# A decoder layer on one core: the prologue spread over the self-attention, gates on GpSimd, and another order of statements

## The chip, the cores and the metric

One core of a Trainium2 chip runs the whole layer in one launch. The metric is the device time of one execution in microseconds (us); the median of three runs stands for a kernel.

## What is computed

The input x has 128 sequences of 64 tokens of 128 numbers; a context `ctx` has the same shape. The reference, cut to what matters:

```python
qkv = x @ (sigma / spectral_norm(W_qkv) * W_qkv)      # 16 heads of 8
x1  = layernorm(x + (causal_softmax(q k^T / sqrt(8)) v) @ W_proj_scaled)
xn, ln = layernorm(ctx), layernorm(x1)                 # 16 heads of 64
out = softmax(mask(q(ln) kv(concat(xn, ln)))) v @ Wout
x2  = layernorm(x1 + layernorm(out))
s   = x2 @ Wq @ keys          # product keys, 8 heads: best of x keys, best of y keys
e   = index of the expert (top 1 of each head), gate = relu(best_x + best_y)
h   = gelu(x2 @ W_in + sum_e gate * (x2 . in_a[e]) * in_b[e])
y   = h @ W_out + sum_e gate * (h . out_a[e]) * out_b[e]
result = layernorm(x2 + y)
```

## The kernel before

Everything is float32, and the work goes in 64 pairs of sequences: 128 tokens fill the 128 partitions. There are three blocks, each with one instruction stream per engine and a barrier after it.

**Prologue** (lines 139 to 286). SP loads the weights. GpSimd makes the constants and sets the two `rows` buffers to zero (L193). VectorE and TensorE work out the spectral norms (`norm_a` ... `norm_c`) and VectorE scales `w_self` (L225 to L229). TensorE multiplies pairs of weights into fold A (query and key), B (value and output) and G (expert query and keys): four groups of four products each (L278), copied by ScalarE (L253) and VectorE (L234). The product that spreads the norms over the partitions (L285) is queued behind the first group of all three folds.

**Self-attention** (`self_attention`, lines 294 to 632). A loop over pairs, in which each engine handles the stage of another pair in the same step: SP loads xqk_t (L367), x_t (L374) and x_row (L380), in this order of its queue; TensorE runs turn, scores with the projection, qkv, values; ScalarE runs spread, q_copy, copy_heads, exps, v_copy, turn_copy (L474); VectorE tops, residual, shift, sum_heads, invert; GpSimd the layernorm's end and normalise (L555). The result of pair t is X[:, t, :], in on-chip memory.

**Cross-attention and experts** (`cross_attention_and_experts`, lines 635 to 1516). A pair's way goes through some seven steps: kv_in is loaded (context from memory, x from X; L804, L806), normalised (L1209, L1218, L1094 to L1100, L957, L1108, L1111), transposed (`inputs_turn`, L822), multiplied with fold A (L839), scored (L855), put through exp (L1007) and scaled (by GpSimd L1143 and ScalarE L1016 in turn), transposed (L865), multiplied with kv (L873) and fold B into y (L882). VectorE takes the moments of y (L1225) and frees its bank with o_row (L1234); `inputs_turn` of the next pair writes the same bank. x2 goes to the similarities (L891), the best keys (L1268, L1302, L1312), the index (L1331) and the gates (L1323, L1334, L1342, L1351), 8 gathers from the table (L1155), and the sums over experts on VectorE (L1371, L1390, L1401, L1434).

What sets the order: each engine's `step(s)` is a list written by hand, and `s.at(d)` names the pair that a statement works on. Semaphores tie the engines together; a statement that waits holds up all that stands behind it in its engine's list. Buffers are double (slot = pair mod 2); SP loads the kv_in of pair s+2 in the step in which it stores the result of pair s-5.

## Time and profile before

| | us |
|---|---|
| median of 3 runs (1803.85 to 1807.0) | 1804.81 |
| the profiled execution | 1806.86 |
| its span in the trace | 1805.1 |
| busy: TensorE, VectorE | 1690.8 (94%), 1671.6 (93%) |
| busy: ScalarE, GpSimd | 1534.7 (85%), 1256.3 (70%) |
| prologue | 0 to 32 |
| self-attention | 32 to 335 |
| cross-attention and experts | 335 to 1805 |

A line of the timeline has the start, the duration, the engine, the line of the kernel, the operation with output and inputs, and in brackets how long the engine was idle before it and what released it. PE is TensorE, PEld its weight loads, DVE VectorE, ACT ScalarE, POOL GpSimd, SPq the DMA queue of SyncE. A float32 product appears as two instructions. Durations of neighbours on an engine overlap a little, since instructions are pipelined. "L822" is line 822.

### The profile page before, as it was taken

What the parts mean: (1) busy time and instruction counts of PE and PEld (TensorE: products, weight loads), DVE (VectorE), ACT (ScalarE), POOL (GpSimd) and SP (SyncE); (2) the same over time, 40 slices, a digit from 0 to 9 for tenths busy, and PEclk for the clock granted to TensorE, in tenths of its full rate; (3) what the DMA queues carried; (4) which work ended last, traced back from release to release, by engine and by line L of the source; (5) the groups of instructions that cost most, each with busy time, mean ns of one, the idle gap of its engine ahead of it and who ended that gap; (6) DMA issues with size and microseconds to landing.
All of it is one profiled execution on the core that took longest, in us unless ns stands there. A gap on an engine that the chain in (4) does not pass through costs nothing.

```text
span 1805.1 us, 49416 instructions
## 1 busy us (share of the span) xinstructions
PE 1690.8 (94%) x13738; PEld 1302.6 (72%) x13738; DVE 1671.6 (93%) x7268; ACT 1534.7 (85%) x4806; POOL 1256.3 (70%) x2011
## 2 busy tenths in 40 slices
PE   4999999599999999999999999999999999999961
PEld 3677777477777777777777777777777777777730
DVE  4999999337999999999999999999999999999997
ACT  1888888388999999999999999999999999999932
POOL 3677777436777777777777777777777777777662
PEclk8999999799999999999999999999999999999975
DMA  4222222001111111111111111111111111111010
GB/s 117 55 65 62 61 62 63 21 8 28 26 28 31 28 25 26 40 33 32 28 33 33 35 32 32 30 32 33 32 30 32 35 32 29 30 35 27 22 24 17
DMA packets 131555, 65.07 MB, mean 36 GB/s; under 512 B 75392, under 2 KB 122880, under 8 KB 131284
## 3 DMA queue, kind: packets, MB, share of 16 engines
q1 hardware_dynamic: 90324, 34.13, 7.4%
q0 software_dynamic: 40960, 27.78, 6.2%
q8 instruction: 115, 1.88, 0.4%
q14 instruction: 156, 1.28, 0.2%
HBM read 227.03 MB, written 4.19 MB: 128 GB/s over the span
## 4 chain that ended last, share of the span: by engine, by line
PE 57%; DVE 12%; issue 5%; ACT 5%; SPq 1%; DMA 1%; POOL 1%; DVEq 0%; ACTq 0%; POOLq 0%
PE bank L839 11%; PE bank L891 9%; PE bank L873 9%; PE bank L855 9%; PE bank L882 9%; PE bank L865 5%; DVE prod L1401 2%; DVE bank L1390 2%; DVE key_y L1312 1%; PE bank L917 1%; DVE bank L1434 1%; PE bank L850 1%; PE bank L822 1%; PE bank L900 1%; ACT xprobs L1007 1%
## 5 line engine op out<-in xcount | busy, mean ns | idle before, releaser
L1155 POOL DMA_INDIRECT rows<-in_table,index x512 | 525.9, 1027 | 205.2 <-issue 138.9
L1007 ACT ACTIVATE xprobs<-bank,ntop 128x128 f32<-128x128 f32 x1024 | 357.0, 361 | 0.0
L855 PEld LDWEIGHTS bank<-kv_t,xq_t 128*128 128x128 f32 x2048 | 250.5, 193 | 61.6 <-issue 60.6
L839 PEld LDWEIGHTS bank<-kv_t,fold_a 128*128 128x128 f32 x2048 | 251.3, 194 | 41.7 <-ACT kv_t L986 39.7
L891 PE MATMUL bank<-fold_g,ex_t 128*128 128x512 f32 x512 | 269.4, 608 | 10.4 <-DVE row_hit L1276 5.6
L839 PE MATMUL bank<-kv_t,fold_a 128*128 128x128 f32 x2048 | 277.0, 279 | 1.8 <-ACT xq_t L997 1.3
L855 PE MATMUL bank<-kv_t,xq_t 128*128 128x128 f32 x2048 | 272.1, 276 | 0.0
L873 PE MATMUL bank<-xprobs_t,kv 128*128 128x512 f32 x512 | 264.6, 599 | 0.0
L1390 DVE SCALAR_TENSOR_TENSOR bank<-rows,lin_g,bank 128x256 f32<-128x256 f32 x512 | 246.1, 481 | 0.4
L882 PE MATMUL bank<-fold_b,z_t 128*128 128x128 f32 x2048 | 239.3, 275 | 0.7 <-ACT z_t L1033 0.7
L882 PEld LDWEIGHTS bank<-fold_b,z_t 128*128 128x128 f32 x2048 | 233.8, 192 | 1.5 <-ACT z_t L1033 1.5
L1007 ACT ACTIVATION_READ_ACCUMULATOR xprobs<-bank,ntop 128x1 f32 x1024 | 208.3, 203 | 0.0
L1401 DVE CUSTOM_DVE_ANT_0 prod<-act_h,rows 128x256 f32<-128x256 f32 x512 | 191.1, 420 | 2.2 <-ACT act_h L1044 0.2
L1193 DVE TENSOR_REDUCE ntop<-bank 128x4 f32<-128x512 f32 x256 | 173.7, 678 | 18.7 <-PE bank L855 18.6
L997 ACT ACTIVATE xq_t<-bank 128x512 f32<-128x512 f32 x256 | 149.6, 584 | 41.5 <-PE bank L839 41.5
L555 POOL TENSOR_TENSOR probs<-probs,inv 128x1024 f32<-128x1024 f32 x64 | 121.7, 1902 | 83.6 <-DVE inv L622 83.6
L1434 DVE SCALAR_TENSOR_TENSOR bank<-rows,lout_g,bank 128x128 f32<-128x128 f32 x512 | 176.1, 344 | 1.1
L865 PEld LDWEIGHTS bank<-ident,xprobs 128*128 128x128 f32 x1024 | 123.9, 141 | 67.2 <-issue 35.2
L1143 POOL TENSOR_TENSOR xprobs<-xprobs,xinv 128x512 f32<-128x512 f32 x128 | 133.0, 1039 | 54.4 <-DVE xinv L1201 47.7
L1016 ACT ACTIVATE xprobs<-xprobs,xinv 128x128 f32<-128x128 f32 x512 | 161.9, 389 | 0.0
L1033 ACT ACTIVATE z_t<-bank 128x512 f32<-128x512 f32 x256 | 150.6, 588 | 4.8 <-PE bank L873 4.7
L865 PE MATMUL bank<-ident,xprobs 128*128 128x128 f32 x1024 | 153.8, 273 | 0.4 <-ACT xprobs L1016 0.4
(161 smaller groups left out, 3795.0 us busy)
## 6 DMA issues: line engine op xcount, KB each, us to landing
x_t<-in_xT SPq DMA_DIRECT2D x128, 64.0 KB, 2.1
rows<-in_table,index POOLq DMA_INDIRECT x512, 2.8
xqk_t<-in_xT SPq DMA_DIRECT2D x64, 64.0 KB, 2.1
x_row<-in_x SPq DMA_DIRECT2D x64, 64.0 KB, 2.3
kv_in<-in_ctx SPq DMA_DIRECT2D x128, 32.0 KB, 2.1
kv_in<-X SPq DMA_DIRECT2D x128, 32.0 KB, 1.9
result<-result SPq DMA_DIRECT2D x64, 64.0 KB, 1.5
factors<-in_wq_t SPq DMA_DIRECT2D x1, 512.0 KB, 4.5
```

The source lines that it names most:

```text
L839: last = nc.tensor.matmul(q_ps[:, h * P:(h + 1) * P], fold_a[:, 4 * c + h, :], x_tokens, start=True, stop=True)
L855: last = nc.tensor.matmul(ps[:, i, :], q_t[n.slot][:, b, h:h + 2, :].rearrange("p h q -> p (h q)"), kv_t[n.slot][:, b, :], start=False, st ...
L865: last = nc.tensor.transpose(turned_ps[:, i * P:(i + 1) * P], probs[u % 2][:, i, :], ident[:, :])
L873: nc.tensor.matmul(z_ps, kv[n.slot][:, u % 2, :], probs_t[u % 2][:, :], start=True, stop=True).then_inc(z_done, 1)
L882: last = nc.tensor.matmul(y_ps, z_t[n.slot][:, h, :, :].rearrange("p b q -> p (b q)"), fold_b[:, h, :], start=(h == 0), stop=(h == HEADS - 1))
L891: nc.tensor.matmul(sims_ps, x_t[n.slot][:, :], fold_g[:, 4 * c:4 * c + 4, :].rearrange("p h k -> p (h k)"), start=True, stop=True).then_in ...
L1007: nc.scalar.activation(probs[u % 2][:, i, :], scores_ps[u % 2][:, i * P:(i + 1) * P], ACT.Exp, bias=ntop[u % 2][:, i:i + 1], accum_out=tot ...
L1155: nc.gpsimd.indirect_dma_start(out=rows[n.slot][:, h, :], out_offset=None, in_=table, in_offset=bass.IndirectOffsetOnAxis(ap=index[n.slot] ...
L1193: nc.vector.tensor_reduce(ntop[u % 2][:, :], scores_ps[u % 2].rearrange("p (i k) -> p i k", i=4), AX_X, ALU.max, negate=True).then_inc(top ...
L1390: nc.vector.scalar_tensor_tensor(hid_ps[:, 0:FFN], weights, lin_g[:, h:h + 1], hid_ps[:, 0:FFN], ALU.mult, ALU.add).then_inc(hidden_step, 1)
L1401: nc.vector.tensor_tensor_reduce(prod[:, h, :], act_h[:, :], rows[n.slot][:, h, A_OUT:A_OUT + FFN], 1.0, 0.0, ALU.mult, ALU.add, lout[:, h ...
L1434: nc.vector.scalar_tensor_tensor(e_resid[n.slot][:, :] if h == FH else out_ps[:, 0:DIM], weights, lout_g[:, h:h + 1], out_ps[:, 0:DIM], AL ...
```

## The change

The prologue's block is gone; its statements stand at the head of the self-attention's streams or between its steps.

- Ahead of the self-attention's loop: the constants, the norms, and fold A, now as two rounds of eight products, each with one 1024-column copy by ScalarE. SP loads only the factors of fold A before the loop. The product that spreads the norms stands between the two rounds. GpSimd sets `v_blocks` to zero before the norms' pow, and `rows` after `self_ready`.
- Inside the loop SP issues, after x_row and before the next xqk_t, the gains and the other weights (steps 6 to 8: 384, 259 and 384 KB), eight pieces of `kv_gb` by DMA instead of by VectorE copies (steps 10 to 17, 32 KB each), the four kv_in loads of pairs 0 and 1 (steps 14 to 21, 32 KB each), and the factors of folds B and G in 16 pieces of 128 KB (steps 22 to 37).
- Folds B and G are made in four rounds in the last steps of the self-attention, in the TensorE stream behind the projection, in the ScalarE stream behind copy_heads.
- The moments, scales, normalisation and gain of kv for pairs 0 and 1 are made in the self-attention (VectorE steps 24 and 36, GpSimd 34 and 46, ScalarE 34 and 46, GpSimd 40 and 52). The cross-attention skips them (`KV_AHEAD = 2`).
- The gates move from VectorE (part of route_1 and route_2, route_3, route_4) to GpSimd (`gates`, five operations); VectorE keeps one reduction (`gate_last`). best_x and best_y become double, and the two waits on gate_sum_done are one pair looser.
- The lists of the cross-attention are written with other offsets and in another order. Set against `scores` of the same pair, the offsets of all stages are as before; the order within a step is what differs. The lists of before are those of the kernel above.

The diff, cut to its core (moved statements that are unchanged, and the old lists, are left out):

```diff
+KV_AHEAD = 2
...
+            def factor_part(t, i):
+                w = (wq_t, wk_t, wv_t, wout, ffn_wq, keys_t)[t]
+                sp.dma_start(factors[:, t, 2 * i:2 * i + 2, :],
+                             w.rearrange("(c p) d -> p c d", p=P)[:, 2 * i:2 * i + 2, :]).then_inc(fold_in[t // 2], 16)
...
+                if 6 <= s.t < 9:
+                    weights(s.t)
+                if 10 <= s.t < 18:
+                    kv_gain_part(s.t - 10)
+                if 14 <= s.t < 22:
+                    kv_load((s.t - 14) // 4, (s.t - 14) % 4)
+                if 22 <= s.t < 38:
+                    factor_part(2 + (s.t - 22) // 4, (s.t - 22) % 4)
             steps(step)
+            sp.wait_ge(weights_in, 12 * 16)
...
+            def folds(kind, half, banks):
+                for k in range(8):
+                    own, c = slice(XH * (k % 2), XH * (k % 2) + XH), 4 * half + k // 2
+                    last = nc.tensor.matmul(banks[:, k % 2, k // 2, :], factors[own, 2 * kind, c, :],
+                                            factors[own, 2 * kind + 1, c, :], start=True, stop=True)
+                last.then_inc(fold_done, 1)
+            pe.wait_ge(fold_in[0], 2 * 16)
+            folds(0, 0, fold_ps[1])
+            pe.wait_ge(norm_c, 2)
+            pe.wait_ge(norm_sq, 2)
+            pe.wait_ge(consts_ready, 3)
+            nc.tensor.matmul(bank[:, 1, 0:2], ones_row[:, :], c_row[:, :], start=True, stop=True).then_inc(norm_cb, 1)
+            folds(0, 1, fold_ps[2])
+            pe.wait_ge(fold_copied, 2)
+            pe.wait_ge(self_ready, 3)
+            pe.wait_ge(const_step, CONSTS)
...
                     nc.tensor.matmul(projected_ps, heads_out_t[:, :], w_self[:, 3 * DIM:4 * DIM],
                                      start=True, stop=True).then_inc(projected, 1)
+                f = n.t - PAIRS
+                if 0 <= f < 4:
+                    pe.wait_ge(shifted, PAIRS)
+                    pe.wait_ge(fold_copied, 2 + f)
+                    pe.wait_ge(fold_in[1 + f // 2], 8 * 16)
+                    folds(1 + f // 2, f % 2, fold_ps[0])
...
+            def fold_copy(count, kind, half, banks):
+                act.wait_ge(fold_done, count + 1)
+                nc.scalar.activation((fold_a, fold_b, fold_g)[kind][:, 8 * half:8 * half + 8, :]
+                                     .rearrange("p (c e) d -> p e c d", e=2), banks, ACT.Copy,
+                                     scale=XH ** -0.5 if kind == 0 else 1.0).then_inc(fold_copied, 1)
+            for half in range(2):
+                fold_copy(half, 0, half, fold_ps[1 + half])
+            def late_fold_copy(n):
+                f = n.t - PAIRS
+                if 0 <= f < 4:
+                    fold_copy(2 + f, 1 + f // 2, f % 2, fold_ps[0])
...
                 spread(s.at(2))
                 q_copy(s.at(2))
                 copy_heads(s.at(-2))
+                late_fold_copy(s.at(2))
                 exps(s.at(1))
                 v_copy(s)
                 turn_copy(s.at(-1))
+                if s.t in (34, 46):
+                    kv_norm((s.t - 34) // 12)
             steps(step)
...
+            for p in range(2):
+                nc.gpsimd.memset(v_blocks[p][:, :, :, :, :].rearrange("p a b c d -> p (a b c d)"), 0.0).then_inc(zeroed, 1)
+            pool.wait_ge(norm_sq, 4)
+            nc.gpsimd.tensor_tensor(norms_p[:, :], norms[:, :], powers[:, :], ALU.pow).then_inc(norm_pow, 1)
+            pool.wait_ge(self_ready, 3)
+            for p in range(2):
+                nc.gpsimd.memset(rows[p][:, :, :].rearrange("p h c -> p (h c)"), 0.0).then_inc(rows_zeroed, 1)
...
                 scale(s.at(-7))
                 norm(s.at(-7))
                 normalise(s.at(-3))
+                if s.t in (34, 46):
+                    kv_scales((s.t - 34) // 12)
+                if s.t in (40, 52):
+                    kv_affine((s.t - 40) // 12)
...
                 sum_heads(s.at(4))
                 invert(s.at(4))
+                if s.t in (24, 36):
+                    kv_moments((s.t - 24) // 12)
...
             def step(s):
...
+                turn(s.at(-3), 0)
+                output(s.at(-4))
+                scores(s.at(-3), 3)
+                turn(s.at(-3), 1)
+                inputs_turn(s.at(-2), s.at(-5))
+                values(s.at(-3), 0)
+                queries(s.at(-2), 0)
+                similarities(s.at(-5), 0)
+                turn(s.at(-3), 2)
+                queries(s.at(-2), 1)
+                values(s.at(-3), 1)
+                similarities(s.at(-5), 1)
+                scores(s.at(-2), 0)
+                queries(s.at(-2), 2)
+                similarities(s.at(-5), 2)
+                expert_turn(s.at(-7))
+                scores(s.at(-2), 1)
+                expert_hidden(s.at(-6))
+                values(s.at(-3), 2)
+                turn(s.at(-3), 3)
+                expert_out(s.at(-7))
+                similarities(s.at(-5), 3)
+                queries(s.at(-2), 3)
+                values(s.at(-3), 3)
+                scores(s.at(-2), 2)
...
+                z_copy(s.at(-2), 3)
+                exps(s.at(-1), 1)
+                turn_copy(s.at(-1), 0)
+                result_norm(s.at(-7))
+                out_norm(s.at(-3))
+                scale(s.at(-1), 1)
+                exps(s.at(-1), 2)
+                inputs_copy(s.at(-1), s, s.at(-3))
+                turn_copy(s.at(-1), 1)
+                z_copy(s.at(-1), 0)
+                q_copy(s, 0)
+                exps(s.at(-1), 3)
+                q_copy(s, 1)
+                turn_copy(s.at(-1), 2)
+                gelu(s.at(-5))
+                z_copy(s.at(-1), 1)
+                scale(s.at(-1), 3)
+                q_copy(s, 2)
+                act_copy(s.at(-5))
+                exps(s, 0)
+                z_copy(s.at(-1), 2)
+                turn_copy(s.at(-1), 3)
+                q_copy(s, 3)
+                kv_norm(s.at(1))
...
+            def gates(n):
+                if not n.real():
+                    return
+                pool.wait_ge(tops_y_done, 2 * (n.t + 1))
+                wait(pool, gate_out_done, n.t)
+                nc.gpsimd.tensor_tensor(gate_sum[:, :], best_x[n.slot][:, :], best_y[n.slot][:, :], ALU.add).then_inc(gate_sum_done, 1)
+                wait(pool, lout_g_done, n.t - 1)
+                pool.wait_ge(index_done, n.t + 1)
+                nc.gpsimd.tensor_scalar(gate_in[:, :], index[n.slot][:, :], float(LAST) - 0.5, None,
+                                        ALU.is_le).then_inc(gate_in_done, 1)
+                pool.wait_ge(gate_sum_done, n.t + 1)
+                nc.gpsimd.tensor_scalar(gate_all[:, :], gate_sum[:, :], 0.0, None, ALU.max).then_inc(gate_all_done, 1)
+                pool.wait_ge(gate_in_done, n.t + 1)
+                pool.wait_ge(gate_all_done, n.t + 1)
+                nc.gpsimd.tensor_tensor(gate[n.slot][:, 0:FH], gate_in[:, :], gate_all[:, :], ALU.mult).then_inc(gate_picked, 1)
+                pool.wait_ge(gate_picked, n.t + 1)
+                wait(pool, gate_done, n.t)
+                nc.gpsimd.tensor_tensor(gate_out[:, :], gate_all[:, :], gate[n.slot][:, 0:FH],
+                                        ALU.subtract).then_inc(gate_out_done, 1)
...
+                out_scale(s.at(-4), 0)
+                scale(s.at(-3), 2)
+                gather(s.at(-6), (0, 1, 2))
+                gather(s.at(-6), (3, 4, 5))
+                gather(s.at(-6), (6, 7))
+                kv_scales(s.at(-1))
+                scale(s.at(-2), 0)
+                gates(s.at(-6))
+                result_scale(s.at(-8))
+                out_scale(s.at(-4), 1)
+                bias_x(s.at(-3))
+                kv_affine(s.at(-1))
...
-                wait(dve, gate_sum_done, n.t)
-                nc.vector.tensor_reduce(best_x[:, 4 * c:4 * c + 4], sims_of(c), AX_X, ALU.max).then_inc(best_done, 1)
+                wait(dve, gate_sum_done, n.t - 1)
+                nc.vector.tensor_reduce(best_x[n.slot][:, 4 * c:4 * c + 4], sims_of(c), AX_X, ALU.max).then_inc(best_done, 1)
...
                 dve.wait_ge(row_code_done, n.t + 1)
+                wait(dve, index_done, n.t)
                 nc.vector.tensor_scalar(row_base[:, :], row_code[:, :], -float(KEYS), float(XROWS * KEYS),
                                         ALU.mult, ALU.add).then_inc(row_base_done, 1)
-                dve.wait_ge(tops_y_done, 2 * (n.t + 1))
-                nc.vector.tensor_tensor(gate_sum[:, :], best_x[:, :], best_y[:, :], ALU.add).then_inc(gate_sum_done, 1)
             def route_2(n):
                 if not n.real():
                 dve.wait_ge(sims_read, 4 * (n.t + 1))
                 dve.wait_ge(row_base_done, n.t + 1)
                 wait(dve, gathered[n.slot], 16 * FH * n.turn)
+                wait(dve, gate_picked, n.t - 1)
                 nc.vector.tensor_tensor(index[n.slot][:, :], row_base[:, :], key_y[:, :, 0], ALU.add).then_inc(index_done, 1)
-                dve.wait_ge(gate_sum_done, n.t + 1)
-                wait(dve, gate_done, 2 * n.t)
-                nc.vector.tensor_scalar(gate_all[:, :], gate_sum[:, :], 0.0, None, ALU.max).then_inc(gate_all_done, 1)
-            def route_3(n):
-                if not n.real():
-                    return
-                dve.wait_ge(index_done, n.t + 1)
-                dve.wait_ge(gate_all_done, n.t + 1)
+            def gate_last(n):
+                if not n.real():
+                    return
+                dve.wait_ge(gate_out_done, n.t + 1)
                 wait(dve, lout_g_done, n.t - 1)
-                nc.vector.scalar_tensor_tensor(gate[n.slot][:, 0:FH], index[n.slot][:, :], float(LAST) - 0.5,
-                                               gate_all[:, :], ALU.is_le, ALU.mult).then_inc(gate_done, 1)
-            def route_4(n):
-                if not n.real():
-                    return
-                dve.wait_ge(index_done, n.t + 1)
-                dve.wait_ge(gate_all_done, n.t + 1)
-                wait(dve, lout_g_done, n.t - 1)
-                nc.vector.scalar_tensor_tensor(gate_out[:, :], index[n.slot][:, :], float(LAST) - 0.5, gate_all[:, :],
-                                               ALU.is_gt, ALU.mult,
-                                               accum_out=gate[n.slot][:, FH:EXP]).then_inc(gate_done, 1)
+                nc.vector.tensor_reduce(gate[n.slot][:, FH:EXP], gate_out[:, :], AX_X, ALU.add).then_inc(gate_done, 1)
...
+                louts(s.at(-7), (4, 5))
+                key_places(s.at(-5), 2)
+                louts(s.at(-7), (6, 7))
+                lout_last(s.at(-7))
+                resid_start(s.at(-7))
+                row_codes(s.at(-5))
+                lout_gates(s.at(-7))
+                invert(s.at(-2), 0)
+                result_aggregate(s.at(-8))
+                tops(s.at(-2), 1)
+                key_tops(s.at(-5), 3)
+                row_codes_end(s.at(-5))
+                resid_sum(s.at(-7), 0)
+                route_1(s.at(-5))
+                key_places(s.at(-5), 3)
+                resid_sum(s.at(-7), 1)
+                route_2(s.at(-5))
+                out_aggregate_2(s.at(-4))
+                resid_sum(s.at(-7), 2)
+                gate_last(s.at(-6))
+                lins(s.at(-6), (0, 1, 2))
+                resid_sum(s.at(-7), 3)
+                lins(s.at(-6), (3, 4))
+                lins(s.at(-6), (5,))
+                invert(s.at(-2), 1)
+                lins(s.at(-6), (6,))
+                lins(s.at(-6), (7,))
+                lin_last(s.at(-6))
+                resid_sum(s.at(-7), 4)
+                tops(s.at(-2), 2)
+                lin_gates(s.at(-6))
+                out_moments(s.at(-3))
+                hidden_sum(s.at(-6), 0)
+                out_gain(s.at(-3))
+                tops(s.at(-2), 3)
+                invert(s.at(-2), 2)
+                hidden_sum(s.at(-6), 1)
+                resid_sum(s.at(-7), 5)
+                hidden_sum(s.at(-6), 2)
+                resid_sum(s.at(-7), 6)
+                hidden_sum(s.at(-6), 3)
+                resid_sum(s.at(-7), 7)
+                hidden_sum(s.at(-6), 4)
+                row_best(s.at(-4), 0)
+                kv_moments(s)
+                hidden_sum(s.at(-6), 5)
+                row_hits(s.at(-4), 0)
+                hidden_sum(s.at(-6), 6)
+                out_add(s.at(-3))
+                hidden_sum(s.at(-6), 7)
+                invert(s.at(-2), 3)
+                resid_sum(s.at(-7), 8)
+                hidden_sum(s.at(-6), 8)
+                row_best(s.at(-4), 1)
+                kv_moments_end(s)
+                result_moments(s.at(-7))
+                row_hits(s.at(-4), 1)
+                louts(s.at(-6), (0, 1))
+                out_moments_2(s.at(-3))
+                louts(s.at(-6), (2, 3))
+                tops(s.at(-1), 0)
+                key_tops(s.at(-4), 2)
```

## Rows read from the trace of the kernel before

**Rows 1.** Busy times of two stretches: us, engines' busy (instructions), TensorE clock, DMA share, GB/s.
```profile
12.00:16.00 4.00, 1.23 (x8) 0.93 (x8) 0.00 (x0) 0.00 (x0) 4.00 (x1) 1.00 1.18 306
1000.00:1200.00 200.00, 199.26 (x1320) 155.38 (x1320) 198.48 (x974) 184.55 (x599) 147.86 (x229) 1.00 0.12 32
```

**Rows 2.** Timeline of one steady pair: start us, duration us, engine, line, operation.
```profile
998.80 0.41 PE L822 MATMUL bank<-ident,kv 128*128 128x128 f32 x2
...
1002.29 0.68 DVE L1268 TENSOR_REDUCE best_x<-bank 128x4 f32<-128x512 f32 x1
...
1019.00 0.30 DVE L1225 BATCH_NORM_STATS2 o_stats<-bank 128x6 f32<-128x128 f32 x1
...
1019.21 0.47 DVE L1390 SCALAR_TENSOR_TENSOR bank<-rows,lin_g,bank 128x256 f32<-128x256 f32 x1
...
1019.80 0.35 DVE L1234 SCALAR_TENSOR_TENSOR o_row<-bank,o_mv,gb 128x128 f32<-128x128 f32 x1
...
1020.30 0.41 PE L822 MATMUL bank<-ident,kv 128*128 128x128 f32 x2
```

**Rows 3.** VectorE's L1225 between 600 and 1600 us.
```profile
L1225 DVE BATCH_NORM_STATS2 o_stats<-bank x46: 273/299/300, 609.1 to 1580.7; 128x6 f32<-128x128 f32 x46
```

**Rows 4.** Timeline of the prologue and the first self-attention matmul.
```profile
9.15 0.93 PEld L278 LDWEIGHTS bank<-factors 64*128 64x128 f32 x8 [1.10 <-DMA factors<-in_wk_t]
...
11.50 10.36 POOL L193 MEMSET rows<- 128x6144 f32 x2
...
17.49 0.58 PE L285 MATMUL bank<-c_row,ones_row 1*128 1x2 f32 x2
...
18.30 3.64 DVE L225 TENSOR_SCALAR w_self<-w_self,c_all 128x128 f32<-128x128 f32 x1
...
34.17 1.23 PE L433 MATMUL bank<-xqk_t,w_self 128*128 128x128 f32 x4 [4.99 <-DMA xqk_t<-in_xT]
```

**Rows 5.** Timeline of the end of the self-attention: a turn_copy and the last values.
```profile
322.30 1.02 ACT L474 ACTIVATE probs_t<-bank 128x1024 f32<-128x1024 f32 x1
...
329.93 0.65 PE L453 MATMUL bank<-probs_t,v_blocks 128*32 128x64 f32 x32 [0.89 <-ACT probs_t L474]
```

**Rows 6.** Timeline of a self-attention pair: an xqk_t load and its use.
```profile
306.32 0.43 SPq L367 DMA_DIRECT2D xqk_t<-in_xT  x1
...
309.37 0.68 PE L433 MATMUL bank<-xqk_t,w_self 128*128 128x128 f32 x4
```

**Rows 7.** Waits between 60 and 300 us: us in total, times, longest.
```profile
PE bank L433 <- DMA xqk_t<-in_xT: 3.8, 6, 0.9
```

**Rows 8.** Chain of waits at the seam: start us, us, what.
```profile
335.25 0.56 SPq L804
...
339.05 0.50 DVE kv_stats L1209 x2
...
341.27 0.89 ACT kv_hat L957 x2
...
343.81 0.70 PE bank L822 x2
```

**Rows 9.** VectorE's groups between 600 and 1600 us: busy us, mean ns, idle before.
```profile
L1351 DVE SCALAR_TENSOR_TENSOR gate_out<-index,gate_all 128x8 f32<-128x8 uint32 x47 | 10.1, 214 | 0.0
L1334 DVE TENSOR_SCALAR gate_all<-gate_sum 128x8 f32<-128x8 f32 x46 | 7.6, 166 | 0.0
```

**Rows 10.** Timeline of the tail: key_tops, index, the last group's first lins.
```profile
1763.13 0.69 DVE L1302 TENSOR_REDUCE best_y<-bank 128x4 f32<-128x512 f32 x1 [0.43 <-PE bank L891]
...
1769.87 0.17 DVE L1331 TENSOR_TENSOR index<-row_base,key_y 128x8 uint32<-128x8 f32 x1
...
1782.71 0.29 DVE L1371 CUSTOM_DVE_ANT_0 prod<-bank,rows 128x128 f32<-128x128 f32 x1 [3.11 <-DMA rows<-in_table,index]
```

**Rows 11.** Timeline: VectorE and GpSimd side by side.
```profile
1014.37 0.29 DVE L1286 TENSOR_TENSOR row_rev<-row_hit,rev_row 128x128 f32<-128x128 f32 x1
1014.38 0.68 POOL L1167 TENSOR_TENSOR e_rstd<-e_eps,mhalf 128x1 f32<-128x1 f32 x1
```

564 lines of the change are left out of this document (230 added, 334 removed).

## The prediction

> **What bounds the kernel now.** I read the busy times by stage first, then the timeline of one steady pair of the cross-attention, then the start, the waits of the self-attention, the seam between the stages, and the end.
>
> In the steady stretch TensorE is busy 199.26 of 200 us and VectorE 198.48 [rows 1]: two engines are full, and the question is which one sets the pair. TensorE starts one pair's `inputs_turn` at 998.80 and the next at 1020.30 [rows 2], 21.50 us, with nothing idle between: I take this as TensorE's own floor. The first and last of 46 `out_moments` are (1580.7 - 609.1) / 45 = 21.59 us apart [rows 3], so some pairs lose about 0.4 us. The chain that can lose them goes through VectorE: `y` must be finished before L1225 starts (1019.00), o_row follows (1019.80 + 0.35), and only then may TensorE transpose the next inputs (1020.30) [rows 2]. VectorE has some 0.1 us in hand there; whatever makes it later lengthens the pair.
>
> **The start.** The prologue is a block of its own. VectorE's first weight scaling, at 18.30, lasts 3.64 us beside GpSimd's two memsets of `rows` (10.36 us from 11.50). It comes that late because the matmul that spreads the norms (17.49) is queued behind folds that wait for their loads. The first self-attention matmul is at 34.17 [rows 4]. After the change only fold A is made ahead. The norms are ready at about 11.9 as now: GpSimd's pow has the `v_blocks` memsets ahead of it, some 0.9 us at the rate of the `rows` memsets (1,024 of 12,288 columns), and they end before its input is there. Eight folds take twice the 0.93 of a group of four [rows 4], from 9.15 to 11.1. The spread runs at 12.0, the second eight to 14.3, and their copy, 1024 columns like the one of 1.02 us [rows 5], ends at 15.5. The scaling, with no memset beside it, and the twenty constants are done by then. First matmul at 15.5 instead of 34.17: **-18.7 us**, ends -16 and -20. The memset now lies at 13.8 to 24.2, beside the first pairs; GpSimd's first work there comes some 13 us after the first matmul, which covers it (uncovered it would cost up to its 10.4). TensorE also no longer pauses between two blocks; what its clock then grants no row of before shows. Its first pairs ran some 3 us longer than steady ones would, so between 0 and -3 us; I take **-1.5**.
>
> **The self-attention, with guests.** Its steady pairs take 4.36 us. SP issues x_row, then the next xqk_t (306.32); TensorE uses it at 309.37 [rows 6]. A load lands 2.1 us after its issue, so 0.9 us is in hand, and six times the load was already late, by 3.8 us in all [rows 7]. The change puts more DMAs between x_row and xqk_t, all on SP's queue. One issue takes 0.56 us [rows 8]; at the 306 GB/s of the prologue [rows 1] 128 KB occupies the DMA engines 0.45 us.
> - Three steps with the large constants (384, 259, 384 KB): 0.5 to 0.9 of issue and 0.9 to 1.3 of transfer, less 0.9: 1.0 each, 3.1 us.
> - Eight `kv_gb` pieces and eight kv_in loads of 32 KB. Where both fall in one step (four times): 2 x (0.6 + 0.12) - 0.9 = 0.54, 2.2 in all; alone they are covered.
> - Sixteen factor pieces: 0.55 + 0.45 - 0.9 = 0.1 each, 1.6.
> - With the slack gone late landings bite more: 6 of 64 were late, so 3 of the 27 crowded steps by a further 0.9: 2.4.
>
> Together **+9.3 us**, ends 0 (all hides) and 18 (each twice as late).
>
> The two early key inputs put 0.50 of statistics and 0.3 of aggregation on VectorE and 0.89 on ScalarE, twice [rows 8], and 2.6 on GpSimd. ScalarE and VectorE are near the loop's bound, GpSimd has a fifth of the pair free: 2 x (0.8 + 0.89) = 3.4, less a bit of idle, **+3**; ends 0 and 5. No engine waits for another here: producer and consumer are several steps apart.
>
> **The end of the self-attention.** Folds B and G, four rounds of eight matmuls and a 1024-column copy, move there. ScalarE's queue runs copy_heads, fold copy, v_copy, turn_copy; TensorE's runs projection, folds, values. The fold copy waits for this step's folds, turn_copy is queued behind it, and values waits for turn_copy. So three pairs (61, 62, 63) are each pushed by 1.8 us of folds, 1.02 of copy and 0.4 of handoffs, 9.7 us; from turn_copy at 322.30 to the last values at 329.93 [rows 5] hardly any of it finds idle time on the chain: **+9.8 us**, ends 3 and 13. The fourth round lies beside the last residual and norm.
>
> **The seam.** In the chain of waits the first kv load is issued at 335.25, statistics at 339.05, normalisation at 341.27, and TensorE starts at 343.81 [rows 8]. Afterwards pairs 0 and 1 have their kv before the seam and TensorE starts at once: **-8.5 us**, ends -7.5 and -9.
>
> **The steady pair.** VectorE loses route_3, route_4, gate_all and gate_sum (0.16 to 0.21 us each [rows 9]) and gains one reduction of eight columns. Starts come about 0.08 before ends (L1225 lasts 0.30, its follower starts 0.21 later [rows 2]), so some 0.4 us of its 21.5 goes. TensorE's work is unchanged, its floor stays 21.50. The order matters through one loop: first similarities, row_best, ... out_moments, o_row, inputs_turn, similarities again. VectorE's part lasts from 1002.29 to 1019.00 [rows 2], 16.7 us. In the new order it gains kv_moments, kv_moments_end, out_add, route_1 and route_2 (0.4 + 0.18 + 0.26 + 0.14) and gate_last (0.1), and loses two resid_sum (0.26 each), route_3 and route_4 (0.28 together): +0.3, 17.0. The similarities end 3.2 us into the pair and y at 20.2, and 17.0 fits exactly. So VectorE waits a little at row_best and is on time at out_moments. I expect 21.53 a pair against 21.59, over 59 full pairs **-4 us**. Ends: all at the floor, -5.5; or the loop 0.3 longer, +14.
>
> GpSimd gets five small operations, some 1.4 us with handoffs, queued ahead of result_scale, out_scale and kv_affine. kv_affine then ends some 0.7 us before inputs_turn; the result comes 2 us later, and with it SP's next kv loads, but kv_moments is 3.5 us later in VectorE's order. expert_out follows act_copy by 0.2 us. I cost these at nothing; the cover is thin everywhere.
>
> **The tail.** From the last key_tops (1763.13) to index (1769.87) are 6.7 us. In the new order row_codes_end, route_1, key_places and route_2 follow almost directly: 2.2 us. The last gathers start 4.5 us earlier, and VectorE, which waited for them until 1782.71, idled 3.1 us there [rows 10]: **-3.5 us**, ends 0 and -5.
>
> **Sum:** -18.7 - 1.5 + 9.3 + 3 + 9.8 - 8.5 - 4 - 3.5 = -14.1 us. The profiled execution took 1806.86 (span 1805.1), which gives 1792.8; it stood 2.05 above the median of 1804.81, so 1791 as a median. About 0.2% (3.6 us) is what a measurement of this kernel can tell from no change.
>
> **Rivals.**
> 1. The guests are nearly free (for: loads in flight overlap, the drain has idle ScalarE time; against: six late loads already). Half of their 22 us goes: 1780. Chance 0.14.
> 2. The guests cost more: twice the load delay (9 more) and the drain at its end (3 more): 1803, no difference. Against: SP idles for much of each pair. 0.07.
> 3. Slower: the VectorE loop decides, from the point where its part passes 17.0 us; each 0.1 more is 6 us. If every pair took 21.95, as the late ones do now, 59 x 0.42 = 25: 1816. For it: no slack on either side of the loop; against: VectorE's total falls. 0.11.
> 4. GpSimd's gates hold VectorE back for their own length: five of 0.19 us are 0.95, less the 0.35 freed, over 59 pairs 35 us: 1826. Against: L1286, which reads two SBUF tensors, took 0.29 us, its usual length, while GpSimd ran L1167 [rows 11]. 0.04. The Trainium skill, "SBUF — State Buffer", section "SBUF: two separate sides", states that VectorE and GpSimd share a port pair under an exclusive lock, also for a VectorE operation with two SBUF inputs beside a GpSimd one that reads SBUF. By that rule the sum would be this rival's; by the row it is the forecast's.
>
> That the change does what it says can be read in the code: no rival there.
>
> The forecast has 0.64. Faster: 0.64 + 0.14 = 0.78; same 0.07; slower 0.11 + 0.04 = 0.15. The range runs from 1777 (rival 1 with every pair at the floor) to 1808; about 0.05 lies below and 0.13 above.
>
> **What would show it.** First self-attention matmul near 15.5; the seam 2 us later than now (335.25 - 18.7 - 1.5 + 9.3 + 3 + 9.8 = 337.2) with TensorE starting within 0.5 us of it; the rows of values after turn_copy pushed apart by 3 us a pair; L1225's successors 21.5 us apart; index 2.2 us behind the last key_tops. The forecast is wrong if those starts lie 21.8 or more apart, or if the self-attention with its guests is not longer than now.

## The result and the profile after

The changed kernel takes 1798.43 us (median of 8 runs, 1793.77 to 1800.79), the kernel before 1806.51 (8 runs): a ratio of 0.9956, 95% interval 0.9944 to 0.9967. That is 8.1 us faster, where the forecast's sum was 14.1. The profiled execution has a span of 1799.1 us and took 1800.79, the slowest of its eight; span against span the gain is 6.0 us. I cut both profiles at the same four events:

| stretch, us | before | after | difference | forecast |
|---|---|---|---|---|
| to the first self-attention matmul | 34.17 | 16.13 | -18.0 | -18.7 |
| from there to the last tops | 284.0 | 294.3 | +10.3 | -1.5 + 9.3 + 3 |
| last tops to TensorE's first cross-attention matmul | 25.6 | 26.8 | +1.2 | +9.8 - 8.5 |
| first to last `inputs_turn` (63 pairs) | 1346.1 | 1349.2 | +3.2 | -4 |
| from there to the end | 115.2 | 112.6 | -2.6 | -3.5 |

Four of the five stretches came out within 1 us of the sum. The steady pairs did not: they got longer instead of shorter, by 7 us against the forecast.

**The start**, timeline of the kernel after (start us, duration us, engine, line, operation). The scaling, 3.64 us beside the memset [rows 4], now takes 0.35 and less, and the second copy of fold A is what the first projection waits for.

```profile
12.42 0.58 PE L335 MATMUL bank<-c_row,ones_row 1*128 1x2 f32 x2 [1.14 <-DVE c_row L642]
12.93 2.08 PE L326 MATMUL bank<-factors 64*128 64x128 f32 x16
...
13.44 0.35 DVE L648 TENSOR_SCALAR w_self<-w_self,c_all 128x256 f32<-128x256 f32 x1
...
16.13 1.22 PE L395 MATMUL bank<-xqk_t,w_self 128*128 128x128 f32 x4 [1.12 <-ACT fold_a L484]
```

**The self-attention**, TensorE's waits from 16 to 337 us (us in total, times, longest). The 3.8 us in 6 times of late xqk_t [rows 7] became 13.9 in 19, +10.1.

```profile
PE bank L395 <- DMA xqk_t<-in_xT: 13.9, 19, 1.7
PE bank L415 <- ACT probs_t L442: 5.0, 4, 2.6
PE bank L400 <- ACT v_blocks L469: 2.9, 2, 2.7
```

**Its end**, timeline of ScalarE and TensorE. ScalarE idles 3.60 us until the folds are done, copies them, and only then makes the v_copy and the turn_copy that TensorE's values (L415) have waited 2.62 us for. The eight turns take 1.97 us instead of 1.09.

```profile
322.77 1.02 ACT L484 ACTIVATE fold_b<-bank 128x1024 f32<-128x1024 f32 x1 [3.60 <-PE bank L326]
323.69 0.55 ACT L469 ACTIVATE v_blocks<-bank 64x128 f32<-64x128 f32 x2
324.27 1.02 ACT L442 ACTIVATE probs_t<-bank 128x1024 f32<-128x1024 f32 x1
```
```profile
325.35 0.96 PE L415 MATMUL bank<-probs_t,v_blocks 128*32 128x64 f32 x32 [2.62 <-ACT probs_t L442]
326.24 1.97 PE L379 MATMUL bank<-ident,probs 128*128 128x128 f32 x8
```

Windows of this stretch: busy us of each engine with its instructions, then TensorE's granted clock as a share of 2.4 GHz, then DMA share and GB/s. TensorE has holes of up to 2.7 us here, and its clock falls to its lower level, 1.2 GHz: means of 0.72, 0.62 and 0.53 are 56%, 76% and 94% of a window at that level.

```profile
320.00:330.00 10.00, 7.27 (x80) 6.27 (x78) 1.53 (x6) 2.81 (x6) 3.45 (x14) 0.72 0.03 9
330.00:340.00 10.00, 5.78 (x59) 4.69 (x60) 0.76 (x3) 3.57 (x5) 2.53 (x8) 0.62 0.04 9
340.00:350.00 10.00, 8.53 (x42) 7.91 (x41) 0.83 (x3) 3.19 (x11) 0.00 (x0) 0.53 0.07 19
```

**The seam**, chain of waits: TensorE is released at 337.22 and starts 0.04 later, where 8.56 us lay before [rows 8].

```profile
337.22 0.04 issue
337.26 0.68 PE bank L909 x2
```

**A steady pair.** The starts of `inputs_turn` are mostly of three kinds now: 21.53 us apart (20 of the last 55 intervals), 21.61 (23), and every fourteenth pair 22.32 (4); the other eight lie between 21.58 and 21.91. Before they were 21.50, with slips of 0.1 to 0.56. First VectorE in a pair of 21.53 (it starts at 1231.91), then the same four instructions in one of 21.61 (start 1361.97):

```profile
1247.02 0.16 DVE L1430 TENSOR_SCALAR row_base<-row_code 128x8 f32<-128x8 f32 x1
...
1251.41 0.68 DVE L1302 TENSOR_REDUCE ntop<-bank 128x4 f32<-128x512 f32 x1
1252.01 0.15 DVE L1474 TENSOR_TENSOR lin_g<-bank,gate 128x9 f32<-128x9 f32 x1
1252.14 0.30 DVE L1334 BATCH_NORM_STATS2 o_stats<-bank 128x6 f32<-128x128 f32 x1
...
1377.07 0.32 DVE L1430 TENSOR_SCALAR row_base<-row_code 128x8 f32<-128x8 f32 x1
...
1381.62 0.68 DVE L1302 TENSOR_REDUCE ntop<-bank 128x4 f32<-128x512 f32 x1
1382.22 0.15 DVE L1474 TENSOR_TENSOR lin_g<-bank,gate 128x9 f32<-128x9 f32 x1
1382.29 0.28 DVE L1334 BATCH_NORM_STATS2 o_stats<-bank 128x6 f32<-128x128 f32 x1
```

Counted from the start of their pair both lists agree to 0.02 us up to L1430, at 15.11. There the second loses 0.15, and `out_moments` (L1334), at 20.23 in the first, comes at 20.32. In the first it had waited 0.06 us for `y`; in the second it is VectorE that is late. GpSimd beside it, in a pair of 22.32 and in the pair of 21.61, and VectorE's row_base in the pair of 22.32:

```profile
1333.09 1.04 POOL L1230 TENSOR_TENSOR xprobs<-xprobs,xinv 128x512 f32<-128x512 f32 x1
...
1376.32 1.04 POOL L1230 TENSOR_TENSOR xprobs<-xprobs,xinv 128x512 f32<-128x512 f32 x1
```
```profile
1333.23 0.93 DVE L1430 TENSOR_SCALAR row_base<-row_code 128x8 f32<-128x8 f32 x1
```

GpSimd's multiplication ends at 1377.36, row_base at 1377.39; in the other pair 1334.13 and 1334.16. This instruction of 0.16 us, when it starts inside the multiplication, ends with it, be that 0.16 or 0.77 us later than it would. The Trainium skill, "SBUF — State Buffer", section "SBUF: two separate sides", states that GpSimd and some VectorE instructions (those of a two-port mode, and those with two SBUF inputs beside a GpSimd operation that reads SBUF) take a shared port pair exclusively, the first one for its whole length. For row_base the trace agrees, though it does not say in which mode row_base ran. The forecast had set this rule aside on two rows [rows 11], and they could not bear it: VectorE had begun 0.01 us ahead of GpSimd there, and GpSimd's operation was a power on one column. The same trace of the kernel before has rows that do bear on it, with a VectorE instruction of two SBUF inputs that starts inside the multiplication:

```profile
732.88 1.04 POOL L1143 TENSOR_TENSOR xprobs<-xprobs,xinv 128x512 f32<-128x512 f32 x1
...
733.24 0.70 DVE L1351 SCALAR_TENSOR_TENSOR gate_out<-index,gate_all 128x8 f32<-128x8 uint32 x1
```

L1351 usually takes 0.16 us, and here it ends 0.02 us behind GpSimd. Its mean of 214 ns in [rows 9], against a median of 160, was the mark of it. So the kernel before had a held instruction too, route_4; the change took that one away and brought another under the multiplication.

**The lateness comes back to its start.** In the pair of 21.61, set against the one of 21.53, GpSimd's first multiplication starts 0.33 us later (1.01 us into the pair instead of 0.68), ScalarE's out_norm 0.48 later (19.23 instead of 18.75), and the next pair's first xinv 0.40 later, which is 0.33 counted from the next start. TensorE's instructions agree within 0.02 us up to the next `inputs_turn`. With GpSimd late, its second multiplication starts at 14.36 instead of 13.89 and reaches over row_base. Row_base is held in 29 of the last 55 pairs, and none of these is shorter than 21.60; of the 26 others 20 are 21.52 to 21.54.

GpSimd's own waits from 500 to 1700 us, after and before. It used to wait 143.9 us for VectorE (2.6 a pair), now 39.7 (0.7 a pair).

```profile
POOL xprobs L1230 <- DVE xinv L1310: 27.7, 55, 0.7
POOL o_eps L1209 <- DVE o_mv L1341: 12.0, 27, 0.5
```
```profile
POOL o_eps L1122 <- DVE o_mv L1232: 85.9, 56, 1.7
POOL rows L1155 <- DVE index L1331: 49.9, 56, 1.5
POOL xprobs L1143 <- DVE xinv L1201: 8.1, 48, 0.5
```

**The tail.** The last key_tops and its index are 2.4 us apart where it was 6.7 [rows 10], and no lins wait for the last gathers any more.

```profile
1760.00 0.69 DVE L1411 TENSOR_REDUCE best_y<-bank 128x4 f32<-128x512 f32 x1 [0.23 <-PE bank L978]
...
1762.44 0.17 DVE L1440 TENSOR_TENSOR index<-row_base,key_y 128x8 uint32<-128x8 f32 x1
```

### The profile page after: what moved, and what is told of

Same layout as the page of the kernel before. It is cut to its first block, busy times and chain, and to the rows that moved or that the text cites. A ratio compares the mean times of both kernels' runs of the same rounds, so it can differ in the third digit from the quotient of the medians.

```text
span 1799.1 us, 49787 instructions
## 1 busy us (share of the span) xinstructions
PE 1698.5 (94%) x13738; PEld 1308.5 (73%) x13738; DVE 1647.9 (92%) x6993; ACT 1543.7 (86%) x4808; POOL 1343.8 (75%) x2333
## 4 chain that ended last, share of the span: by engine, by line
PE 63%; DVE 8%; issue 5%; POOL 4%; ACT 1%; DVEq 0%; POOLq 0%; ACTq 0%
PE bank L926 11%; PE bank L978 11%; PE bank L942 10%; PE bank L960 10%; PE bank L969 10%; PE bank L952 5%; POOL rows L1263 2%; PE bank L1004 1%; DVE bank L1484 1%; PE bank L937 1%; PE bank L987 1%; PE bank L909 1%; DVE key_y L1421 1%; DVE prod L1495 1%; DVE bank L1528 1%
## 5 line engine op out<-in xcount | busy, mean ns | idle before, releaser
L1263 POOL DMA_INDIRECT rows<-in_table,index x512 | 538.4, 1052 | 155.0 <-issue 151.1
L926 PEld LDWEIGHTS bank<-kv_t,fold_a 128*128 128x128 f32 x2048 | 256.1, 193 | 71.2 <-ACT kv_t L1073 40.0
L978 PE MATMUL bank<-fold_g,ex_t 128*128 128x512 f32 x512 | 273.9, 617 | 10.6 <-DVE row_hit L1385 8.5
```

Source lines behind the costliest of these rows:

```text
L926: last = nc.tensor.matmul(q_ps[:, h * P:(h + 1) * P], fold_a[:, 4 * c + h, :], x_tokens, start=True, stop=True)
L978: nc.tensor.matmul(sims_ps, x_t[n.slot][:, :], fold_g[:, 4 * c:4 * c + 4, :].rearrange("p h k -> p (h k)"), start=True, stop=True).then_in ...
L1263: nc.gpsimd.indirect_dma_start(out=rows[n.slot][:, h, :], out_offset=None, in_=table, in_offset=bass.IndirectOffsetOnAxis(ap=index[n.slot] ...
```

## The experiments

All of them edit the changed kernel unless said otherwise; "pairs" is the stretch from the first to the last `inputs_turn`, 1349.2 in it. Medians are of 4 to 11 runs; two kernels are compared here by their medians, whose runs scatter by 3 us or so either way, and by the stretches of their profiles, of which each kernel has one.

**The same kernel again.**

> The changed kernel once more, unchanged, as the level for the three beside it. If its time is set by the same things each time, its pairs of the cross-attention start 21.53 or 21.61 us apart with some four of 22.3, its self-attention has about 14 us of late key and query inputs, and its median lies within 3 us of 1798.4. If the 1793.8 to 1800.8 of its eight runs come from one stage, this profile shows which: either the late inputs (the self-attention longer or shorter) or the share of pairs at 21.61.

Measured: 1799.55 (1796.44 to 1801.89). Pairs 1349.9; 56 of the 63 intervals are the same within 0.02 us, and one of the four slips is 22.76. Late xqk_t 13.8 us in 17 times; the first matmul is at 16.8 instead of 16.1. One part of the spread is the self-attention: in the eight profiles here whose self-attention runs the same code up to the last tops, it lasts 290.8 to 294.3 us, with 11.8 to 13.9 of late xqk_t, and the rest is 279.0 to 280.8. A difference of 3 us in this stretch shows little by itself.

**row_base out of SBUF.**

```
-        row_base = sb("row_base", [P, FH])
+        row_base = bank[:, 6, FFN + 24:FFN + 24 + FH]
```

> row_base is written to a free piece of PSUM instead of SBUF; the order of every engine stays. Theory A (one VectorE instruction, row_base, is held until GpSimd's 1.04 us multiplication of xprobs ends, and what it loses reaches o_row and TensorE): row_base lasts its 0.16 us in every pair, the pairs at 21.61 go to 21.53, the four of 22.3 shrink to 21.6 or less, and the kernel is 3 to 5 us faster than the changed kernel. Rival B (what lasts longer is TensorE's own sequence, and row_base waits for something else or costs nothing on the path): row_base may be short but the starts of the pairs stay where they are, less than 1 us.

Measured: 1797.28, 2.3 below the kernel beside it, which is within the scatter. No row_base is held now, all 64 last 0.15 to 0.17 us:

```profile
L1430 DVE TENSOR_SCALAR bank<-row_code x64: 150/157/170, 401.1 to 1756.4; 128x8 f32<-128x8 f32 x64
```

But the pairs of 21.61 became 21.57, not 21.53, and three of the four slips 22.26 (the first is 22.78); pairs 1348.5. In the pairs of 21.57 GpSimd's second multiplication still starts at 14.38. The hold is real and worth half of the 0.08; theory A explains only that. In the pair after a long pause of the gathers, gate_last now waited for GpSimd itself:

```profile
1333.25 0.16 DVE L1447 TENSOR_REDUCE gate<-gate_out 128x1 f32<-128x8 f32 x1 [0.55 <-POOL gate_out L1253]
```

**TensorE's old order.** TensorE's list of the cross-attention goes back to the relative order of the kernel before.

> Only TensorE's list of the cross-attention goes back to the order of the kernel before (expert_turn ahead of the third similarities, expert_out right after scores 1, expert_hidden ahead of the last similarities); all other lists stay new. Theory B (two handoffs of the new order cost TensorE 0.04 us a pair, 21.53 against 21.49): the shortest pairs are 21.49 and the kernel gains 2 to 3 us if the pairs at 21.61 go too, 1 to 1.5 if they stay. Theory A (VectorE's chain sets the pairs at 21.61 and the slips of 0.8): those stay, and the gain is 1 us or less.

Measured: 1902.06, 103 us slower, every pair 23.34. TensorE's waits from 1000 to 1200 us:

```profile
PE bank L1004 <- ACT act_t L1142: 13.2, 9, 1.5
```

Both theories missed: expert_out stood 0.2 us behind act_copy, the new ScalarE list makes act_copy later, and so TensorE stops 1.5 us a pair. The lists of the engines are one piece. Whether the 0.04 us by which the shortest pair has grown (21.53 against 21.49) comes from TensorE's order stays open; the rows only show where it lies: the similarities behind expert_out take 0.93 us to their successor, others 0.86.

**The borrowed loads behind xqk_t.**

```
                                  ).then_inc(qt_loaded[n.slot], 16)
+                if 6 <= s.t < 9:
+                    weights(s.t)
...
                 n = s.at(-1)
...
-                if 6 <= s.t < 9:
-                    weights(s.t)
...
```

> In each step of SyncE's list the borrowed loads (large constants, kv_gb, kv_in, factor pieces) stand right behind the load of xqk_t instead of right ahead of the next one. Theory C (xqk_t lands late because these issues stand ahead of it): the waits of the projections for xqk_t fall from 13.9 us to 5 or less and the self-attention is 8 to 10 us shorter. Rival D (the landings are late because more transfers run at the same time, or as in the kernel before by themselves): the waits stay over 10 us and the gain is below 3 us.

Measured: 1790.03, 9.5 less. The waits are below those of the kernel before, and the self-attention is 285.9 us long against 294.3:

```profile
PE bank L395 <- DMA xqk_t<-in_xT: 3.2, 8, 0.6
```

The same transfers run; so what cost most of the time was their place in SyncE's queue.

**The fold copy last.**

```
                 copy_heads(s.at(-2))
-                late_fold_copy(s.at(2))
                 exps(s.at(1))
                 v_copy(s)
                 turn_copy(s.at(-1))
+                late_fold_copy(s.at(2))
```

> In ScalarE's list of the self-attention the copy of the late folds (B and G) stands behind exps, v_copy and turn_copy of its step instead of ahead of them. The end of the self-attention, last tops of VectorE to the seam, took 26.8 us in the changed kernel against 17.1 before. If the forecast's reason for that (the values of three pairs wait behind the fold copy on ScalarE: waits of 2.6, 2.6 and 2.0 us there) is right, these waits go below 1 us each and the kernel gains 4 to 7 us. Rival: the four rounds of folds and copies are a chain of their own through one place in PSUM, and only trade places with the values: the waits move to the folds and the gain is below 2 us.

Measured: 1785.94, 12.5 to 13.6 less, twice the expected. From the last tops to the seam it is 17.12 us, the 17.07 of the kernel before (318.18 to 335.25), so 9.7 less: the late folds cost nothing in this place. The values wait 0.2 us at most, and TensorE's clock falls later and for a shorter time:

```profile
315.37 1.02 ACT L442 ACTIVATE probs_t<-bank 128x1024 f32<-128x1024 f32 x1 [0.46 <-PE bank L379]
316.69 1.02 ACT L484 ACTIVATE fold_b<-bank 128x1024 f32<-128x1024 f32 x1 [0.30 <-PE bank L326]
```
```profile
320.00:330.00 10.00, 5.72 (x72) 4.71 (x68) 1.10 (x5) 3.19 (x5) 3.95 (x13) 0.86 0.08 21
330.00:340.00 10.00, 8.33 (x58) 7.60 (x56) 2.21 (x5) 5.77 (x23) 1.04 (x1) 0.80 0.03 8
340.00:350.00 10.00, 9.45 (x63) 7.00 (x62) 2.31 (x8) 9.69 (x39) 2.23 (x5) 1.00 0.00 1
```

The first pair behind the seam takes 15.67 us instead of 17.91, 2.2 less. This part did not come again: with the same edit the first pair takes 17.02, 18.01 and 17.98 us in three trials below (c2_guests_fold, c3_all_moves, d1_out_scale_first). TensorE's mean clock from 320 to 330 us, right behind the seam, is 0.64 in the first and 0.53 in the last of them. So 9.7 us belong to the place of the copy; the 2.2 go with a clock that fell later in this one profile.

**No early key inputs.** KV_AHEAD = 0, and kv_load, kv_moments, kv_scales, kv_norm, kv_affine out of the self-attention.

> The two early key inputs are taken out of the self-attention (their loads, statistics, scales, normalisation and affine), and pairs 0 and 1 are prepared behind the seam as in the kernel before; all else is as in the changed kernel. By the forecast's terms the seam costs 8.5 us more (TensorE's first cross-attention matmul that much behind the end of the self-attention), the self-attention is 3 us shorter by the work and 2 by the loads, net 3 to 4 us slower. If the early inputs cost the self-attention nothing (the measured length left no room for the 3), it is 6 to 8 us slower. If they cost more than they bring, it is faster.

Measured: 1803.37, 3.8 to 4.9 more than the changed kernel. Last tops to TensorE's first matmul 35.2 us against 26.8, so the seam is worth 8.4. The self-attention is 290.5 long against 294.3, and against a mean of 293.0 over the eight profiles of the same code. So the early inputs cost it some 2.5 us, or 3.5 to 4.6 by the medians (8.4 less the 3.8 to 4.9). How that divides into work and later xqk_t is not shown: its 11.6 us of late xqk_t and the 278.9 of the rest both lie at the lower edge of the scatter. The kernel before has 280.2 of the rest, 1.3 more, with TensorE's clock at 0.82 in its first 40 us instead of 1.00; one profile each, so this too is a rough size.

**The gates back on VectorE.** gate_sum, gate_all and the two products of the kernel before, in the new order, with double best_x and best_y.

```
-                gate_last(s.at(-6))
+                route_3(s.at(-5))
+                route_4(s.at(-5))
```

> The gates go back to VectorE (gate_sum behind row_base, gate_all behind index, the two products with index where gate_last stood), in the new order. Theory A2 (GpSimd is nearly full with the gates, its lateness holds row_base and gate_last, but VectorE's chain from the first similarities to out_moments has no slack either): GpSimd idles over 2 us a pair again, and VectorE's chain grows by 0.25 to 0.4 us, so pairs start 21.8 to 21.95 apart: 12 to 25 us slower than the changed kernel. Rival E (the gates on GpSimd are what costs the pairs their 0.08 and the slips): pairs at 21.53, 3 to 5 us faster than the changed kernel.

Measured: 1813.61, 14 to 15 us slower, as theory A2 has it. Pairs 21.79 apart, 1362.5 in all; TensorE waits for o_row in nearly each (from 1000 to 1200 us):

```profile
PE bank L909 <- DVE o_row L1321: 1.7, 8, 0.6
```

GpSimd idles 2.5 us a pair again, its second multiplication starts at 13.9 in nearly all pairs, and row_base is held only in the four slips. So the gates are what makes GpSimd late. But in this order VectorE's chain has no slack at all, and the move of the gates is worth 13 us of it, at the price of a full GpSimd. The slips stay here too, 0.84 above the other pairs and once 1.21, with as much idle time in GpSimd as before the change.

**One resid_sum behind o_row.**

```
-                resid_sum(s.at(-7), 4)
                 tops(s.at(-2), 2)
...
                 tops(s.at(-2), 3)
+                resid_sum(s.at(-7), 4)
                 invert(s.at(-2), 2)
```

> One resid_sum (0.26 us) of VectorE's list goes from ahead of out_moments to behind o_row; nothing else. Theory A (VectorE's part from the first similarities to out_moments, 17.0 us, has no slack; the hold of row_base by GpSimd pushes it over by 0.08 in half of the pairs and by more in four): the pairs at 21.61 go to 21.53, the slips of 0.8 shrink to 0.5 or so, 3 to 4 us faster than the changed kernel. Rival B (the 21.61 come from TensorE's own list or from GpSimd's loop through X and the probabilities): starts unchanged, below 1 us.

Measured: 1800.40, no gain, pairs 1352.3. Nearly all starts are 21.61 apart now, and the hold of row_base shows in 43 of some 55 pairs instead of 29. VectorE's chain to out_moments was relieved, but invert(2) came behind the resid_sum, at 0.78 us of the pair where it was 0.37 or 0.70, and with it GpSimd's multiplication, at 1.09 where it was 0.68 or 1.02. This speaks against VectorE's chain alone as the cause and for a loop that passes through xinv and GpSimd.

**result_scale behind.** GpSimd's result_scale behind bias_x, ScalarE's result_norm behind z_copy(0).

> On the changed kernel: GpSimd's result_scale (three operations, 1.2 us) goes behind out_scale and bias_x, and ScalarE's result_norm behind turn_copy and z_copy, so that out_norm no longer stands behind them. Theory F (the pairs at 21.61 and the slips of 0.8 come from a loop through GpSimd, ScalarE and VectorE: out_scale, out_norm, the probabilities, xinv, GpSimd's multiplication, its eight gathers, the gates, out_scale of the next pair; the gates made it as long as TensorE's own pair): nearly all pairs at 21.53 or below, the four slips shrink by half or more, 4 to 6 us faster than the changed kernel. Theory A (VectorE's chain with the held row_base): pairs stay at 21.61, slips at 0.8, below 1 us. The rest above 21.49 would be TensorE's own order.

Measured: 1992.89, 194 us slower, and no test of theory F: it opened another loop. SyncE stores the result ahead of the next key inputs, these land after VectorE wants them (VectorE's waits from 1000 to 1200 us):

```profile
DVE kv_stats L1318 <- DMA kv_in<-X: 23.6, 8, 3.2
```

The forecast had costed the later result at nothing because kv_moments comes 3.5 us later. That was right, with some 2.8 us in hand: in the changed kernel a pair's last key input is issued at 1036.45, takes 1.9 us to land (median), and is wanted at 1041.13.

**Loads and fold copy together.**

> On the changed kernel: the borrowed loads right behind xqk_t, and the copy of the late folds behind turn_copy, both at once. If the two costs are separate (late inputs in the loop, ScalarE's queue at the end), the gains add: 9.5 and 12.5 to 13.5, so 1776 to 1778. If they share a cause (a late input hides a late fold or the reverse) less than 18 us.

Measured: 1779.74, 19 to 20 us less (ratio to the kernel before 0.9861, 0.9846 to 0.9876). Self-attention 283.3, its end 17.13, pairs 1348.6: The end is as in the kernel with that edit alone; the self-attention is 2.6 shorter than with the loads alone and the first pair 1.4 longer than with the copy alone, both within what such stretches vary by. The sum would be 1776.4 to 1777.5; the medians' scatter covers the rest.

**All three moves.** With the result_scale of c1.

> The three moves together. If theory F holds they add: 1771 to 1774. If the move of result_scale does nothing in the steady pairs: as the kernel with the two moves of the self-attention, within 1 us.

Measured: 1979.55. It carries the same wait of VectorE for key inputs as c1, and tells nothing more.

**out_scale first, mended.** On the kernel of the two moves (the last edit is in SyncE's store of the result):

```
-                result_scale(s.at(-8))
                 out_scale(s.at(-4), 1)
+                result_scale(s.at(-8))
...
-                result_norm(s.at(-7))
                 out_norm(s.at(-3))
                 scale(s.at(-1), 1)
+                result_norm(s.at(-7))
...
-                n = s.at(-5)
+                n = s.at(-6)
```

> On the kernel with the loads behind xqk_t and the fold copy behind turn_copy (1779.7): GpSimd's result_scale goes one place back, behind out_scale; ScalarE's result_norm goes behind out_norm and the multiplication of the probabilities, where ScalarE has idle time; and SyncE stores each result one pair later, so that the next key inputs no longer wait for it (this removes what made the last trial of this move slow). Theory F (a loop through GpSimd's list, out_norm and the probabilities, 21.6 us long, makes the pairs of 21.61 and the slips of 0.8): nearly all pairs at 21.53, the four slips below 0.5, 4 to 6 us less, 1774 to 1776. Theory A (only VectorE's chain with the held row_base): the starts stay, within 1 us of 1779.7. A further wait opened by the move would show as starts over 21.7.

Measured: 1777.27, ratio to the kernel before 0.9842 (0.9825 to 0.9859), the fastest here, but 2.5 below the kernel that it edits where 4 to 6 were expected. Of the last 55 intervals of `inputs_turn`, 41 are 21.52 to 21.54, where the kernel that it edits had 24 and the changed kernel 20; ten are still 21.60 to 21.73. Pairs 1346.9 against 1348.6, though its first pair is 1.0 longer. GpSimd's second multiplication starts at 13.9 in most pairs now. The four slips stayed at 0.8, with row_base at 0.94 in each. So theory F's loop accounts for most of the pairs of 21.61, and the slips are not cured by it. The trial changes two lists and the store together; their parts are not told apart.

## Why the prediction was right or wrong

- **Start.** Right but for 0.6 us: the first matmul at 16.13 instead of 15.5 (the spread at 12.42, the second folds 12.93 instead of 12.4, the copy not until 15.06). The memset is covered as forecast. In the other profiles the first matmul lies between 15.7 and 16.8.
- **Clock after no pause.** -1.5 forecast. The clock is 1.00 in the first 40 us instead of 0.82, so the mechanism is there; its worth comes out as -1.3 from one profile of each, within the scatter.
- **Late loads.** +9.3 forecast (one of its terms, three late landings of 0.9, is 2.7 and not 2.4), +10.1 measured and 8.0 to 10.1 over the eight profiles. The reason holds: with the loads behind xqk_t the waits are 3.2, less than before the change.
- **Early inputs.** Forecast +3 for their work, with their loads within the 9.3. Work and loads together measured 2.5 to 4.6. That the whole stretch came out at +10.3 against +10.8 is in part luck: over the eight profiles of the same code it is +6.8 to +10.3.
- **End of the self-attention.** +9.8 forecast, 26.8 - 17.1 = +9.7 measured, with the mechanism named. What it left out is the clock, which is at its lower level behind the seam. The kernel before paid the same there (first pair 18.13 us against 17.91), so the sum did not suffer.
- **Seam.** -8.5 forecast, 8.4 by the run without early inputs; it lies at 337.2, as forecast.
- **Tail.** -3.5 forecast, -2.6 measured, and -3.6 when the same kernel was profiled again; index 2.4 us behind the last key_tops, 2.2 forecast.
- **Steady pair: the step that failed.** "VectorE waits a little at row_best and is on time at out_moments. I expect 21.53 a pair." VectorE's part is the forecast's 17.0 us (3.24 to 20.23) and fits exactly, as the run with the gates back shows. But 21.53 was the shortest pair, not the mean, which over the last 56 pairs is 21.65. TensorE's floor, which the forecast kept at 21.50, rose by 0.04, about 2.4 us in all. Above 21.53 lie another 6.8 us in the last 55 pairs: nearly half of the pairs run 0.08 late in a loop through GpSimd (1.9 us), four slip by 0.8 (3.2), and eight in between add 1.7.
- **The term behind it:** "GpSimd gets five small operations, some 1.4 us with handoffs ... I cost these at nothing." They took 1.9 us (2.6 idle became 0.7) and closed a loop about as long as the pair: xinv, the multiplication, eight gathers, the scales, the gates, out_scale, ScalarE's out_norm and probabilities, xinv. With the gates off GpSimd its lateness is gone, and with out_scale ahead of result_scale most of the pairs of 21.61 are gone too. What makes the slips as long as 0.8 stays open, but for where they begin (the gathers' pause, below). I had looked at what ends late in one pair, not at whether lateness comes back to its own start.
- **Rivals.** Rival 3 (VectorE's loop decides) did not come: 0.26 us less on VectorE's chain gained nothing. But that chain has no slack either, since the gates put back on it cost 13 us. Rival 4 (the port) named a real mechanism, but not its place: not the gates, one row_base in half of the pairs. By its own hold it cost 0.04 us in these and 0.06 in three of the four slips, some 1 us in all against the 35 of the rival.

## What to carry to other kernels

When every list fits within 0.1 us, add up each cycle (over all engines and queues, across the pair's boundary) before costing an added operation at nothing; an engine at 80% busy can be full. A guest in a queue costs by its place: the same loads and copies cost 10 us each ahead of the critical instruction and next to nothing behind it. An order of one engine can't be judged or put back alone: one list reverted cost 103 us, two statements moved 194. And a group whose mean duration stands above its median (214 ns against 160 here) is worth opening before a rival is set aside.

## What was not expected of the hardware

- GpSimd's eight gathers a pair follow each other with 0.30 us between them, but after every 112 of them (14 pairs, 302 to 303 us) there is one pause of 1.57 us (0.89 to 0.94 before the change). It stands ahead of the same four gathers in all 14 profiles, also where 14 pairs take 350 us, so it goes by the count of gathers and not by time; its reason is not shown. Each lies in one of the four slips. In the kernel before the pauses cost 0.45 us each. That GpSimd had more time in hand then does not explain the difference: with the gates back on VectorE it idles 2.5 us a pair, the pause is 1.60 and the slips are 0.84 and more.

```profile
1322.64 1.01 POOL L1263 DMA_INDIRECT rows<-in_table,index  x1 [1.57 <-issue]
1323.96 1.01 POOL L1263 DMA_INDIRECT rows<-in_table,index  x1 [0.31 <-issue]
```

- VectorE's row_base (a tensor_scalar of 128x8) with input and output in SBUF is held until a GpSimd operation of 128x512 ends, and is not held when its output is in PSUM (0.16 us in all 64). Input and output in SBUF are not enough for it: row_code (L1404, a reduction of 128x128) lies wholly inside the same multiplication 36 times between 500 and 1680 us and takes 0.27 us each time. Beside GpSimd's operations of 128x1 to 128x8 no group of VectorE's instructions was longer than usual by more than 0.05 us.
